# Routed experts: loads of empty runs sent to the unused weight slot, four gather buffers, and the first loads moved beside the shared experts

**Profile.** How to read it: one execution, slowest core, us unless ns; L and a number is a source line. 1 busy time by engine, 2 the same in 40 slices (tenths; PEclk the granted TensorE clock), 3 DMA queues, 4 the chain that set the end, 5 groups by cost and what they waited for, 6 DMA issues and landing times. The chain is left out here.

```text
span 3075.4 us, 102515 instructions
## 1 busy us (share of the span) xinstructions
PE 2687.3 (87%) x37928; PEld 2055.7 (67%) x37929; DVE 1587.0 (52%) x6672; ACT 1146.6 (37%) x3371; POOL 931.5 (30%) x2014
## 2 busy tenths in 40 slices
PE   7999999999999799899489999988897999988950
PEld 3499999999999577676123333327797888888940
DVE  4377777777777454444467667752632333333320
ACT  3244444444444244445136666662121111111100
POOL 0044444444444433331412212100070333333310
PEclk9955555555555799999779999997898999999975
DMA  3134333433343222221253343314003555565458
GB/s 137 50 131 147 139 140 137 147 139 140 138 147 139 80 72 67 66 63 45 60 91 78 70 90 76 65 18 184 20 24 128 138 131 127 126 171 139 75 171 330
DMA packets 114986, 340.94 MB, mean 111 GB/s; under 512 B 22176, under 2 KB 52640, under 8 KB 107120
## 3 DMA queue, kind: packets, MB, share of 16 engines
q1 hardware_dynamic: 94064, 291.60, 29.6%
q0 software_dynamic: 19744, 41.50, 7.4%
q10 hardware_dynamic: 1056, 6.29, 0.5%
HBM read 207.50 MB, written 135.23 MB: 111 GB/s over the span
## 5 line engine op out<-in xcount | busy, mean ns | idle before, releaser
L1476 DVE TENSOR_REDUCE neg_max<-c_s 128x1 f32<-128x512 f32 x512 | 317.6, 682 | 130.9 <-PE c_s L1544 130.1
L1420 ACT ACTIVATE w_stage<-c_t 128x512 f32<-128x512 f32 x512 | 281.2, 597 | 163.2 <-PE c_t L1553 158.6
L500 PE MATMUL ps_r<-h,w_lo 128*128 128x8 f16 x4096 | 332.2, 169 | 0.0
L504 PE MATMUL ps_n<-h,w_hi 128*128 128x16 f16 x4096 | 331.5, 174 | 0.0
L500 PE MATMUL ps_n<-h,w_lo 128*128 128x8 f16 x4096 | 326.7, 168 | 0.0
L504 PE MATMUL ps_z<-h,w_hi 128*128 128x16 f16 x4096 | 317.9, 174 | 0.0
L504 PE MATMUL ps_r<-h,w_hi 128*128 128x16 f16 x4096 | 314.3, 174 | 0.0
L500 PE MATMUL ps_z<-h,w_lo 128*128 128x8 f16 x4096 | 313.1, 168 | 0.0
L500 PEld LDWEIGHTS ps_r<-h,w_lo 128*128 128x128 f16 x4096 | 263.0, 105 | 2.4
L2279 PE MATMUL e_gu<-ring,x_hi 128*128 x952 | 259.2, 335 | 4.7 <-DMA ring<-w_split 4.7
L500 PEld LDWEIGHTS ps_n<-h,w_lo 128*128 128x128 f16 x4096 | 262.8, 104 | 0.0
(11 more groups left out here) (308 smaller groups left out, 6928.6 us busy)
## 6 DMA issues: line engine op xcount, KB each, us to landing
ring<-w_split SPq DMA_DIRECT2D x36, 2176.0 KB, 11.4
wi_hi<-w_all SPq DMA_DIRECT2D x64, 612.0 KB, 3.8
w_split<-wi_lo SPq DMA_DIRECT2D x64, 612.0 KB, 3.1
w_split<-wi_hi SPq DMA_DIRECT2D x64, 612.0 KB, 3.3
q_st<-q_parts SPq DMA_DIRECT2D x128, 128.0 KB, 2.9
q_parts<-parts SPq DMA_DIRECT2D x32, 192.0 KB, 2.5
q_st<-q_parts SPq DMA_DIRECT2D x32, 192.0 KB, 3.1
q_parts<-parts SPq DMA_DIRECT2D x16, 384.0 KB, 2.6
```

Source lines behind the costliest of these rows:

```text
L500: pe.matmul(gate_view(g, c // HC)[:, c % HC, 0, :], w_lo[:, k, cols(g, c)], h16[:, k, 0, :], start=False, stop=False, skip_group_check=True)
L504: return pe.matmul(gate_view(g, c // HC)[:, c % HC, :, :], w_hi[:, k, cols(g, c)], h16[:, k, :, :], start=False, stop=last, skip_group_che ...
L1420: nc.scalar.activation(probs[4 * (k % 2) + i][:], ps_t[i % 2][:], ACT.Exp).then_inc(s_exp, 1)
L1476: nc.vector.tensor_reduce(neg_max[l % 2][:, i:i + 1], ps_s[RING[i]][:], AX_X, ALU.max, negate=True)\
```

**Timings so far.**

- median of 3 runs: 3077.23 us (3077.06 to 3080.68)
- the profiled execution: 3077.2 us, span 3075.4 us
- TensorE, VectorE, GpSimd busy over the span: 87%, 52%, 30%
- routed tiles' pace on TensorE, undisturbed: 6.7 us a tile (products for `e_y` begin at 2590.62 and at 2597.30 us)
- 12 matmuls of one product, undisturbed: 1.93 us
- gather and add, median from issue to landing: 4.2 and 4.8 us
- load of weights, one DMA, median to landing: 11.4 us
- first and last DMA of weights for the routed experts: issued at 2359.2 and 3051.0 us
- last slice of 40 of the page: 330 GB/s, TensorE 0 tenths busy

**Reference program.**

```python
# x: 2048 rows of 512 (8 x 256 tokens); I = 352, E = 16, TOP_K = 4, two shared experts
logits = x @ gate_w.T
# groups of 4 experts; the logits outside the best 2 of 4 groups are set to 0
probs = softmax(logits)
topk_w, topk_ids = top_k(probs, 4)
combine = zeros(T, E).at[rows, topk_ids].add(topk_w * 16)
for wgu, wd, c in experts:
    out += c[:, None] * ((silu(x @ wgu[:, :I]) * (x @ wgu[:, I:])) @ wd)
out += silu_and_mul(x @ shared_gate_up) @ shared_down
```

**Modification.** Four things are done. A load of an empty run no longer waits for the end of the tiles; `run_at` holds, for each run place, the slot that the load goes to, and for empty ones it is the slot that the last run with rows does not use. The rows are gathered into four buffers instead of two, the gather issued ahead of `add(t)` is that of tile t + 4 instead of t + 3, and the tile loops are unrolled by four instead of two. The slot list and the first three gathers are issued in the stage of the shared experts. The load of the first routed expert is issued there too, once the last block's products with the first shared expert's weights are done, and ahead of the last block's store. The diff, cut to its core:

```diff
...
+XBUFS = 4
+EARLY = 3
...
 def load_expert(sp, w_split, e, ring, at, loaded):
 
     for part in range(2):
-        sp.dma_start(ring[:, (2 * at + part) * WCOLS:(2 * at + part + 1) * WCOLS].bitcast(F32), w_split[part][:, bass.ds(e * WCOLS, WCOLS)])\
+        sp.dma_start(ring[:, bass.ds(at + part * WCOLS, WCOLS)].bitcast(F32), w_split[part][:, bass.ds(e * WCOLS, WCOLS)])\
           .then_inc(loaded, 16)
...
+def gather_rows(pool, seqT, x_rows, s, t):
+
+    wait(pool, s.s_x[t % 2], 16 * (t // 2))
+    into = seqT[:, t % XBUFS * D:(t % XBUFS + 1) * D]
+    pool.indirect_dma_start(into, None, x_rows, bass.IndirectOffsetOnAxis(ap=s.slots[:, t, 0:1], axis=0))\
+        .then_inc(s.s_x[t % 2], 16)
...
-            with sp.Fori(NB // 2, NB) as b:
+            with sp.Fori(NB // 2, NB - 2) as b:
                 store(b)
+            for i in range(2):
+                sp.wait_ge(s_rows_st[i], 16 * TILES // 2)
             sp.wait_ge(s_scatter, 16 * TOPK * TILES)
             sp.dma_start(s.slots[:].rearrange("p c o -> p (c o)"), slot_list.rearrange("(p c) o -> p (c o)", p=P))\
               .then_inc(s_slots, 16)
+            store(NB - 2)
+
+            sp.wait_ge(s_free, 1)
+            sp.wait_ge(s.s_ld, 16 * EXPERT_LOADS * SHARED)
+            load_expert(sp, w_split, sp.value_load(s.run_expert[0:1, 0:1], min_val=0, max_val=E - 1), s.ring, 0, s.s_ld)
+            store(NB - 1)
             sp.wait_ge(s_slots, 16)
             sp.wait_ge(s_sums, 16 * NB)
-            for i in range(2):
-                sp.wait_ge(s_rows_st[i], 16 * TILES // 2)
...
+            pool.wait_ge(s_slots, 16)
+            for t in range(EARLY):
+                pool.wait_ge(s_xlo, 2 * t + 2)
+                gather_rows(pool, seqT, x_rows, s, t)
...
-                then(nc.vector.scalar_tensor_tensor(begin[:], have[:], -float(NT), begin[:], ALU.mult, ALU.add))
-                then(nc.vector.tensor_scalar(s.run_begin[:], begin[:], float(NT + 1), None, ALU.add))
+                then(nc.vector.tensor_scalar(s.run_begin[:], begin[:], 1.0, None, ALU.add))
...
+                then(nc.vector.tensor_scalar(s.tile_at[:], turns[:], float(2 * WCOLS), None, ALU.mult))
+                then(nc.vector.tensor_scalar(spare[:], turns[:, NT - 1:NT], -1.0, 1.0, ALU.mult, ALU.add))
+                then(nc.vector.scalar_tensor_tensor(other[:], odd[:], spare[:, 0:1], have[:], ALU.subtract, ALU.mult))
+                nc.vector.tensor_scalar(s.run_at[:], other[:], spare[:, 0:1], float(2 * WCOLS), ALU.add, ALU.mult)\
+                    .then_inc(s_eid, 1)
...
+                    if isinstance(b, int) and b == NB - 1 and c == NCH - 1:
+                        mm.then_inc(s_free, 1)
...
-            for t in range(2):
-                step(t, t % 2)
-            with eng.Fori(1, (NT - 1) // 2 - 1) as h:
-                for q in range(2):
-                    step(2 * h + q, q)
-            for t in range(NT - 3, NT):
-                step(t, t % 2)
+            for t in range(XBUFS):
+                step(t, t % XBUFS)
+            with eng.Fori(1, NT // XBUFS) as h:
+                for l in range(XBUFS):
+                    step(h * XBUFS + l, l)
+            for t in range(NT - NT % XBUFS, NT):
+                step(t, t % XBUFS)
...
-            for r in range(E):
-                wait(sp, s_ld, 16 * EXPERT_LOADS * r)
+            for r in range(1, E):
+                sp.wait_ge(s_ld, 16 * EXPERT_LOADS * (SHARED + r))
                 e = sp.value_load(s.run_expert[0:1, r:r + 1], min_val=0, max_val=E - 1)
-                if r >= RING:
+                if r < RING:
+                    at = r * 2 * WCOLS
+                else:
+                    at = sp.value_load(s.run_at[0:1, r:r + 1], min_val=0, max_val=(RING - 1) * 2 * WCOLS)
 
                     sp.wait_ge(s_y, sp.value_load(s.run_begin[0:1, r - RING + 1:r - RING + 2], min_val=1, max_val=NT + 1))
-                load_expert(sp, w_split, e, s.ring, r % RING, s_ld)
+                load_expert(sp, w_split, e, s.ring, at, s_ld)
...
-                wait(pool, s_xT, t - 1)
-                pool.indirect_dma_start(x_in[t % 2], None, x_rows, bass.IndirectOffsetOnAxis(ap=s.slots[:, t, 0:1], axis=0))\
-                    .then_inc(s_x[t % 2], 16)
+                wait(pool, s_xT, t - XBUFS + 1)
+                gather_rows(pool, seqT, x_rows, s, t)
 
             def add(t):
 
@@ -2173,11 +2206,10 @@
                 pool.indirect_dma_start(sums, bass.IndirectOffsetOnAxis(ap=s.slots[:, t, 0:1], axis=0), y_sb[t % 2], None,
                                         compute_op=ALU.add).then_inc(s_add, 16)
 
-            for t in range(4):
-                gather(t)
+            gather(EARLY)
             for t in range(NT):
-                if t > 0 and t + 3 < NT:
-                    gather(t + 3)
+                if t + XBUFS < NT:
+                    gather(t + XBUFS)
                 add(t)
...
```

More of the change, by code:

```diff
@@ L1672, in experts @@
         s.ident = sb("ident_e", [P, P])
-        s.run_expert, s.run_begin = (sb(n, [1, E], I32) for n in ("run_expert", "run_begin"))
+        s.run_expert, s.run_begin, s.run_at = (sb(n, [1, E], I32) for n in ("run_expert", "run_begin", "run_at"))
         s.tile_at, s.tile_loads = (sb(n, [1, NT], I32) for n in ("tile_at", "tile_loads"))
@@ L1704, in share_and_route @@
     C = SHARED * NCH
-    POOL_SETUP = 14
+    POOL_SETUP = 15
     PEELED = 3
@@ L1748, in share_and_route @@
         runs, turns = sb("runs", [1, NT]), sb("turns", [1, NT])
+        odd, other, spare = sb("odd", [1, E]), sb("other", [1, E]), sb("spare_slot", [1, 1])
         slot_k = sb("slot_k", [P, TOPK, TILES])
@@ L1755, in share_and_route @@
         s_rows_st = [sem("rows_st0"), sem("rows_st1")]
-        s_wl, s_xhi, s_xlo = (sem(n) for n in ("wl", "xhi", "xlo"))
+        s_free, s_xhi, s_xlo = (sem(n) for n in ("free", "xhi", "xlo"))
         s_gu, s_silu, s_hid, s_hhi, s_hlo = (sem(n) for n in ("gu", "silu", "hid", "hhi", "hlo"))
@@ L1766, in _ @@
             sp.dma_start(gw[:], gate_wT.rearrange("(k p) n -> p k n", p=P)).then_inc(s_gw, 16)
-            load_expert(sp, w_split, E, s.ring, 0, s_wl)
+            load_expert(sp, w_split, E, s.ring, 0, s.s_ld)
             sp.wait_ge(s_id, POOL_SETUP)
@@ L1774, in _ @@
               .then_inc(s_init, 16)
-            sp.wait_ge(s_wl, 16 * EXPERT_LOADS)
-            load_expert(sp, w_split, E + 1, s.ring, 1, s_wl)
+            sp.wait_ge(s.s_ld, 16 * EXPERT_LOADS)
+            load_expert(sp, w_split, E + 1, s.ring, 2 * WCOLS, s.s_ld)
             for i in range(TILES):
@@ L1817, in _ @@
                       allow_small_or_imprecise_dtypes=True).then_inc(s_id, 1)
-            pool.wait_ge(s_id, 11)
+            pool.iota(odd[:], [[0, E // 2], [1, 2]], base=0, channel_multiplier=0,
+                      allow_small_or_imprecise_dtypes=True).then_inc(s_id, 1)
+            pool.wait_ge(s_id, 12)
             pool.affine_select(out=s.ident[:], in_=s.ident[:], compare_op=ALU.not_equal, fill=1.0, base=0,
@@ L1980, in route_slots @@
                 then(nc.vector.tensor_reduce(runs[:], begun, AX_X, ALU.add))
-                then(nc.vector.tensor_scalar(s.tile_loads[:], runs[:], float(16 * EXPERT_LOADS), None, ALU.mult))
+                then(nc.vector.tensor_scalar(s.tile_loads[:], runs[:], float(16 * EXPERT_LOADS),
+                                             float(16 * EXPERT_LOADS * SHARED), ALU.mult, ALU.add))
                 then(nc.vector.tensor_tensor(beyond, runs[:, :, None].broadcast_to((1, NT, SLOTS)),
@@ L1986, in route_slots @@
                 then(nc.vector.tensor_tensor(turns[:], turns[:], runs[:], ALU.add))
-                nc.vector.tensor_scalar(s.tile_at[:], turns[:], float(2 * WCOLS), None, ALU.mult).then_inc(s_eid, 1)
+                then(nc.vector.tensor_scalar(s.tile_at[:], turns[:], float(2 * WCOLS), None, ALU.mult))
[3 more added lines that the diff above has]
+                    .then_inc(s_eid, 1)
                 then(nc.vector.scalar_tensor_tensor(slot[:], start[:, None, :].broadcast_to((P, TILES, E)), float(RTILE),
@@ L2066, in block_of @@
                     if isinstance(b, int) and b == 0 and m == 0:
-                        pe.wait_ge(s_wl, 16 * EXPERT_LOADS * (h + 1))
+                        pe.wait_ge(s.s_ld, 16 * EXPERT_LOADS * (h + 1))
                     wait(pe, s_hid, C * b + (c - 2))
@@ L2101, in _ @@
             block_of(2)
-            with pe.Fori(PEELED, NB) as b:
+            with pe.Fori(PEELED, NB - 1) as b:
                 block_of(b)
+            block_of(NB - 1)
 def routed_experts(nc, seqT, w_split, x_rows, sums, out, s):
@@ L2114, in halves @@
             return [flat[:, q * cols:(q + 1) * cols] for q in range(2)]
-        x_in = [seqT[:, q * D:(q + 1) * D] for q in range(2)]
-        y_sb = [seqT[:, (2 + q) * D:(3 + q) * D] for q in range(2)]
+        x_in = [seqT[:, q * D:(q + 1) * D] for q in range(XBUFS)]
+        y_sb = [seqT[:, (XBUFS + q) * D:(XBUFS + 1 + q) * D] for q in range(2)]
```

(17 more changed lines are left out.)

**After the run.** The kernel now needs 3.4% less time.

The changed kernel takes 2972.49 us (2969.97 to 2976.54, 4 runs) against 3078.95 us of the kernel before beside it: a ratio of 0.9655, 95% interval 0.9639 to 0.9672, which is 106 us less. The profiled execution's span is 2974.8 us, 100.6 us less than before; it was the longest of the four, so the traces differ by somewhat less than the medians.

A forecast was written before the change was run, and what follows sets the result against it. TensorE sets the pace at 6.7 us a tile, except where weight loads fill the DMA engines and at the end, where only loads run. 3077 - 87 + 45 - 52 - 4 = 2979 us; predicted 2978 us, range 2945 to 3008.

The forecast's parts named there:

- The end: Behind the last tile: seven loads of empty runs, about 13.4 us each, no longer delay the output; 86.6 us removed.
- The stops of TensorE: In the routed tiles: gathers issued one tile earlier remove all seven stops, 7.5 us each; 52 us removed.
- The price of hiding the loads: Last tiles beside eight loads: eight tiles take 13.4 us instead of 6.7, less some slack; 45 us added.
- The forecast's other case: Last tiles beside the loads: adds slip through between loads, giving about 2940 us; no chance stated.
- The seam: Between shared and routed stages: load starts some 9 us earlier, but the stage's end waits for it; 4 us removed.

**Why the prediction was nearly right, and where it was not.**

**The main cause.** The kernel became 106 us faster (3078.95 to 2972.49 us; the forecast was 2978 us) because seven loads of weights that no tile reads no longer stand between the last tile and the output, and because seven stops of TensorE for late gathers are gone. In the two traces tile 78 to the end shrank by 87.1 us and tiles 0 to 60 by 53.3 us; the last tiles, beside eight loads, gave 40.9 us back. With the seven loads put back behind the last tile the kernel took 3025.6 us, and with the gathers issued one tile later, as before, 3030.6 us.

**The end, forecast 87 us, was 87.1 us, but the close match is in part luck.** The output was issued at 3051.44 us before and at 2959.11 us after. It had waited in SyncE's order behind loads whose only conditions were the end of the tiles and the landing of the load before. The forecast took the whole saving for this wait, from the landing of the last add at 2964.8 us. That is the landing of the last add but one. The last one is issued here (start us, us, what, idle time of GpSimd before it and what ended it):

```profile
2965.57 1.55 POOL L2173 DMA_INDIRECT sums<-seqT,slots  x1 [3.98 <-DMA sums<-seqT,slots]
```

It is issued 2.6 us behind the first of the seven loads, and takes 12.5 us to land. From the issue of the last add to that of the output it is 85.9 us before and 4.9 us after, 81.0 us saved. The output itself gave 8.3 us more, which the forecast did not have: the program ends 24.0 us after its issue before, with a load still on its way ahead of it, and 15.7 us after. From tile 78 to the issue of the last add 2.1 us were lost. The sum in the forecast was also off: seven loads of 13.4 us would be 93.8 us and not 86.6 us. The trace of before has six steps from the issue of one load to that of the next, 17.7 us for the first, beside the last add, and 14.0 us for the others; the seventh load is issued 0.9 us ahead of the output, which does not wait for its landing.

**The stops of TensorE, forecast 52 us, were 53.3 us.** The forecast had seven stops of 7.5 us, and said that a gather beside a load takes 11.8 us and that issuing it one tile (6.7 us) earlier just covers this. The trace of before shows such a stop behind the load that is issued at 2824.45 us (GpSimd: start us, us, what, idle time before it and what ended it):

```profile
2825.54 1.59 POOL L2173 DMA_INDIRECT sums<-seqT,slots  x1 [3.89 <-DVE seqT L2237]
2827.43 0.98 POOL L2166 DMA_INDIRECT seqT<-x_rows,slots  x1 [0.30 <-issue]
2838.55 1.58 POOL L2173 DMA_INDIRECT sums<-seqT,slots  x1 [10.13 <-DMA sums<-seqT,slots]
```

The gather stands in GpSimd's order behind the add that waits for VectorE, so it is issued 3.0 us behind the load. It lands 11.8 us later, at 2839.20 us, and TensorE has waited about 6 us for it. After the change a gather issued at 2720.14 us, 3.0 us behind a load, also takes 12.0 us, but its tile comes one later and TensorE does not wait. With four buffers and the old gather order the stops came back in full (3030.6 us, seven tiles at 14.5 to 14.8 us), so the order is the cause and the buffers are only its means.

A stop costs 8.0 us: 6 us of wait and 2 us in which the matmuls behind it run slower, 12 of them taking 3.4 us and not 1.93 us. The granted clock of the kernel before shows it (A:B us, then the length, then busy us of TensorE's matmuls and weight loads, VectorE, ScalarE and GpSimd with instruction counts, granted clock, DMA share, GB/s):

```profile
2820.00:2833.00 13.00, 13.00 (x78) 12.06 (x76) 4.96 (x8) 2.27 (x6) 3.91 (x4) 1.00 0.83 263
2833.00:2839.00 6.00, 0.20 (x2) 0.00 (x0) 0.56 (x1) 0.74 (x2) 0.46 (x1) 0.76 0.89 347
2839.20:2843.50 4.30, 4.26 (x17) 4.26 (x18) 0.69 (x1) 0.59 (x1) 1.91 (x2) 0.57 0.64 105
2843.60:2850.00 6.40, 6.40 (x40) 6.04 (x39) 2.43 (x4) 1.35 (x3) 2.58 (x2) 1.00 0.20 29
```

TensorE stands idle in the second stretch, works in the third at 0.57 of the upper clock, so mostly at the lower of its two levels, and is back at the upper one in the fourth. The Trainium skill, page "TensorE: Matmul & The Clock Gate", section "What's actually happening", has TensorE at 1.2 GHz when it is not kept busy and at 2.4 GHz when it is. The granted clock in the trace agrees: also in the kernel after it is 1.00 of the upper level from 2640 to 2779 us, without stops, and 0.89 from 2779 to 2918 us, where tiles wait. Seven stops of 8.0 us are 56 us; tiles 0 to 60 of the kernel after take 3 us more than 60 times 6.7 us, which leaves the 53.3 us.

**The price of hiding the loads, forecast 45 us, was 40.9 us, but its step was wrong and the number came out by luck.** The forecast had one tile per load and 13.4 us per load, as if each add landed with the load beside it. The chain of the kernel after shows what came instead (start us, us, what):

```profile
2779.04 12.25 DMA sums<-seqT,slots
...
2792.08 4.99 DMA sums<-seqT,slots
...
2797.87 13.31 DMA sums<-seqT,slots
...
2811.98 4.70 DMA sums<-seqT,slots
...
2817.48 13.61 DMA sums<-seqT,slots
...
2831.88 12.28 DMA sums<-seqT,slots
...
2844.95 4.85 DMA sums<-seqT,slots
```

The loads are issued at 2777.97, 2794.26, 2813.86, 2832.75 and 2849.80 us. An add issued 0.8 to 4.0 us behind a load takes 11.7 to 13.6 us; one issued 1.6 to 4.9 us ahead of the next load slips through in 4.7 to 5.0 us. The add at 2831.88 us, issued only 0.9 us ahead of a load, still takes 12.28 us. So 14 adds, not eight, are issued from 2779 to 2918 us beside the eight loads. But the loads themselves slow down: they follow each other every 17.8 us ((2902.78 - 2777.97) / 7) and not every 13.4 or 14.0 us. The forecast had too few tiles per load and too short a time per load, and the two errors nearly cancel. The forecast's other case, that adds slip through between loads and the time is about 2940 us, saw half of this: they do slip, and the time was not 2940 us. With the eight loads left out the kernel took 2934.4 us, and the last tiles ran at 6.7 us each; so the loads are the cause of the loss.

Adds and loads lengthen each other side by side: adds go from about 4.8 us to between 11.7 and 13.6 us, and the step from load to load from 14.0 to 17.8 us. The load issued at 2777.97 us had not landed before about 2794 us, when the next was let go, yet the add issued behind it, at 2779.04 us, landed at 2791.29 us. On how they share the DMA engines, the Trainium skill, page "DMA: Bandwidth & Descriptors", section "Queues, rings and completion order", says that each DMA engine takes turns between the queues that have work, a packet at a time. The trace agrees with it as far as it goes, since the add did not have to wait for the end of the load ahead of it.

That the gathers are not the limit there is shown: with the gathers issued eight tiles ahead TensorE no longer waits for them, VectorE's waits for adds grow from 26.6 to 71.8 us, and the time stays (2972.1 us). In the chain that ended last the adds follow each other without a gap of more than 0.8 us from 2779 to 2925 us. Not settled is how much of the 41 us comes from the serial order of the adds and how much from the DMA engines being full, 0.88 of the stretch. Adds that overlap were not tried; they could touch the same rows of `sums`.

**The seam, forecast 4 us, was 4.6 us.** The first routed load is issued 3.85 us ahead of the last store of the shared experts (2354.24 and 2358.09 us) and not 4.7 us behind it. The next stage began only at 2369.6 us, when that store had landed: behind the load it took 11.0 us, and 3.0 us before. The load itself had landed 2 us earlier. So of the two that the forecast had the stage's end wait for, it was the store that set it. The first transposes and splits then stood in a row with nothing beside them. No run undid the seam alone, but it can be set apart in the traces: from the last store to tile 0 it is 32.8 us before and 32.2 us in the kernel where only the empty loads were moved, and 27.4 to 28.2 us in all five kernels with the new seam.

**What to carry to other kernels.**

- An engine that issues loads and the output in one order makes the output wait for loads that nobody reads. Look for what stands between the last result and its store, and give useless work the earliest moment at which its buffer is free; leaving it out is better still (another 38 us here).
- Where transfers stop the compute engine, look at which instruction the late transfer was issued behind. A buffer more helps only if the order of issue uses it.
- Hidden transfers are not free where the work beside them has its own chain of small transfers: here seven loads left the end, which gave 87 us, and the eight loads in a row beside the last tiles cost 41 us.

**What the runs showed of the hardware that was not expected.**

- The landing of a small indirect add depends on where its issue stands to that of a load: 4.7 to 5.0 us when issued 1.6 us or more ahead of the next load, 11.7 to 13.6 us when issued behind one or 0.9 us ahead of one.
- Loads of 2 x 2,176 KB followed each other every 14.0 us alone (14.6 us in the run with the seven loads put back) and every 17.8 us beside gathers and adds, at a DMA share of 0.88 and 308 GB/s.
- The four DMAs of the output took 18.4 us in the median to land when issued at once behind a load, and 10.0 us in the kernel after; with the seven loads put back it was 18.2 us. From their issue to the end of the span it is 24.0 us before and 15.7 us after.
